# Late projections fed from the early ring and from weights loaded ahead, the gate product on GpSimd, and the step sizes one pair later

**Profile.** The page is one execution under the profiler, slowest core; times in us unless marked ns, Lnnn a source line. Parts: engine busy times, 40 slices in busy tenths (PEclk is TensorE's granted clock), DMA queues, the critical chain, the costliest instruction groups (busy, mean ns, idle before and its releaser), DMA issues. The chain is left out here.

```text
span 704.8 us, 8511 instructions; the slowest of 8 cores (695.1 to 704.8 us)
## 1 busy us (share of the span) xinstructions
PE 600.4 (85%) x2306; PEld 336.0 (48%) x2306; DVE 612.2 (87%) x1190; ACT 417.1 (59%) x1011; POOL 414.2 (59%) x190
## 2 busy tenths in 40 slices
PE   5979999999866687687598898898888679998997
PEld 5824444478643354343344444454454345454543
DVE  4999898749837999999999999999999999996722
ACT  2560113225337678777878888888888788761210
POOL 0180000021509989979879989989989989861100
PEclk9989999999986869988989999999999999999999
DMA  8131233147735006100000110200103200004401
GB/s 250 51 122 60 75 102 93 60 149 203 195 77 140 33 0 233 40 1 32 33 1 32 31 63 30 76 19 32 33 0 106 107 4 27 1 0 123 165 31 45
DMA packets 25624, 50.66 MB, mean 72 GB/s; under 512 B 5136, under 2 KB 13608, under 8 KB 25192
## 3 DMA queue, kind: packets, MB, share of 16 engines
q1 hardware_dynamic: 24712, 47.02, 21.8%
q10 hardware_dynamic: 864, 3.10, 1.5%
HBM read 48.18 MB, written 1.92 MB: 71 GB/s over the span
## 5 line engine op out<-in xcount | busy, mean ns | idle before, releaser
L988 POOL TENSOR_TENSOR drive<-du,raw_bc 128x1280 f32<-128x1280 f32 (+1 forms) x97 | 263.3, 2730 | 32.6 <-DVE pair L1026 21.0
L1026 DVE TENSOR_TENSOR_SCAN pair<-pair,drive 128x642 f32<-128x642 f32 x96 | 144.0, 1500 | 0.4 <-issue 0.4
L1156 PE MATMUL y_ps<-s4T,ident 128*128 128x320 f32 x256 | 91.1, 482 | 44.0 <-DVE s4T L1032 43.9
L900 ACT ACTIVATE pair<-span,a_par 128x320 f32<-128x320 f32 x256 | 124.9, 518 | 0.0
L638 PE MATMUL u_ps<-xnT,w_place 128*128 128x512 f32 (+1 forms) x352 | 114.6, 485 | 7.7 <-ACT raw_bc L299 5.2
L1156 PE MATMUL y_ps<-prod,ident 128*128 128x320 f32 x256 | 89.5, 475 | 21.4 <-DVE prod L1032 21.4
L891 ACT ACTIVATE warm_decay<-span,a_par 128x320 f32<-128x320 f32 x128 | 66.8, 522 | 44.9 <-DVE warm_decay L1020 44.9
L1156 PEld LDWEIGHTS y_ps<-s4T,ident 128*128 128x128 f32 x256 | 49.0, 205 | 90.0 <-DVE s4T L1032 70.9
L1098 PE MATMUL dt_ps<-xnT,w_g_sb 128*128 128x320 f32 x256 | 88.1, 455 | 0.0
L638 PEld LDWEIGHTS u_ps<-xnT,w_place 128*128 128x128 f32 x352 | 57.6, 193 | 61.8 <-issue 52.0
L988 POOL TENSOR_TENSOR w_place<-du,raw_bc 128x1280 f32<-128x1280 f32 x32 | 78.4, 2450 | 4.1 <-DVE pair L1026 3.7
(11 more groups left out here) (254 smaller groups left out, 889.5 us busy)
## 6 DMA issues: line engine op xcount, KB each, us to landing
w_place<-in_w_u SPq DMA_DIRECT2D x31, 512.0 KB, 4.0
w_g_sb<-in_w_g SPq DMA_DIRECT2D x16, 512.0 KB, 3.5
w_place<-in_w_out SPq DMA_DIRECT2D x4, 1280.0 KB, 9.6
w_place<-in_w_out SPq DMA_DIRECT2D x3, 1024.0 KB, 7.4
w_place<-in_rows ACTq DMA_DIRECT2D x4, 512.0 KB, 8.4
w_a_sb<-in_w_a SPq DMA_DIRECT2D x1, 2048.0 KB, 12.1
w_b_sb<-in_w_b SPq DMA_DIRECT2D x1, 2048.0 KB, 15.2
raw_bc<-bc_scr SPq DMA_DIRECT2D x8, 186.0 KB, 7.6
```

The costliest lines, as they stand in the source:

```text
L900: act.activation(by_state(p)[:, x, 1:], span[:, c % 2, step], ACT.Exp, scale=a_par[:, k:k + 1]).then_inc(fexp_ok, 1)
L988: pool.tensor_tensor(to, steps_u, rows, ALU.mult).then_inc(drive_ok, many)
L1026: dve.tensor_tensor_scan(states[p % 2], states[p % 2], drive[p % RING_U][:, 1], 0.0, ALU.mult, ALU.add).then_inc(scan_ok, 1)
L1156: mm = pe.matmul(y_ps, ident[:], prod[p % RING_C][:, x], start=False, stop=(n == N - 1 and x == PAIR - 1))
```

**Old kernel.**

| | us |
|---|---|
| time, median of 3 runs | 707.47 |
| lowest and highest run | 704.07, 715.28 |
| the profiled execution's own time | 706.55 |
| its span on the slowest core | 704.8 |
| spans of the 8 cores | 695.1 to 704.8 |

**Computes.**

```python
proj = hidden_states @ W_in.T                      # D = 2048 channels, then as many of gate
u, gate = jnp.split(proj, 2, axis=-1)
u = silu(causal_conv4(u) + conv_b)                 # depthwise, 4 taps
dt, Bm, Cm = jnp.split(u @ Wx.T, [R, R + N], axis=-1)   # R = 64, N = 16, each then rmsnorm
delta = softplus(dt @ Wdt.T + dt_bias)
state = exp(d_t * A) * state + (d_t * u_t) * B_t   # for each token, [D, N]
y_t   = einsum('bdn,bn->bd', state, C_t)
y = (ys + u * D_param) * silu(gate)
return y @ W_out.T
```

**Change tried.** Three things. (1) The late projections begin with chunks 14 and 15, whose weights still lie in the ring from the early part (RESIDENT); the next five (chunks 0 to 4, AHEAD) take weights loaded during the early part into the room of `c_bc`; the last nine use the ring. `chunk_of` renames the chunks everywhere in the late part. The broadcast loads of B and C (`load_bc`) are issued between the last weight loads and no longer after them, on the same queue. (2) ScalarE copies the gate's projection out of `g_ps` to `s_gate`, and GpSimd multiplies it by the sigmoid before the third drive of the next chunk. (3) `spans` of the next chunk run at state 10, before at state 8.

```diff
-MS_EARLY_AT, SQUARES_EARLY_AT, ROOTS_EARLY_AT, RMS_EARLY_BEFORE, BC_EARLY_AFTER = 4, 2, 4, 6, 11
+MS_EARLY_AT, SQUARES_EARLY_AT, ROOTS_EARLY_AT, RMS_EARLY_BEFORE, BC_EARLY_AFTER = 4, 2, 4, 6, 4
+RESIDENT, AHEAD = 2, 5
+        w_ahead = room_c[:, 0:AHEAD * KC * P].rearrange("p (r k t) -> p r k t", r=AHEAD, k=KC)
+        BEHIND = DC - RESIDENT - AHEAD
+        chunk_of = lambda kind, c: c if kind == EARLY else (c - RESIDENT) % DC
...
@@ -259,26 +264,35 @@
                 sp.wait_ge(s4_st, DMA * 4 * (x + 1))
                 sp.dma_start(s4_rows[heads[x], :], a["s4_scr"][heads[x], :]).then_inc(ks_ld[x], DMA)
 
-            for j in range(RING_W, 2 * DC):
+            for j in range(RING_W, DC):
                 load_wu(j)
                 if j == RING_W + 1:
                     sp.dma_start(w_x, a["w_x"]).then_inc(cst_ld, DMA)
-                if j == DC + RING_W:
+                for x in range(2):
+                    if j == S4_AFTER[x] + RING_W:
+                        store_s4(x)
+                        load_s4(x)
+                if j >= S4_AFTER[1] + RING_W:
+                    for r in range(2 * (j - S4_AFTER[1] - RING_W), min(2 * (j - S4_AFTER[1] - RING_W) + 2, AHEAD)):
+                        sp.dma_start(w_ahead[:, r], a["w_u"][r]).then_inc(wa_ld, DMA)
+            lo = 0
+            for r in range(BEHIND):
+
+                sp.wait_ge(u_mm, (DC - 2, DC + 1, DC + 2)[r] if r < RING_W else DC + AHEAD + r)
+                sp.dma_start(w_u[:, (DC + r) % RING_W], a["w_u"][AHEAD + r]).then_inc(wu_ld[(DC + r) % RING_W], DMA)
+                if r == 1:
                     sp.wait_ge(ln_tr, TXT_TILES + 1)
                     sp.dma_start(xs[:], a["rows"][WARM:WARM + P, :]).then_inc(res_ld, DMA)
-                if j == DC + BC_EARLY_AFTER:
+                if r == BC_EARLY_AFTER:
                     sp.wait_ge(ssm_ok, 1)
                     for g in range(STAGES):
                         stage_bc(sp, halves_of(ssmT[R:R + N])[:, :, BC_LATE:], ssmT[R + N:RBC, WARM + BC_LATE:], stage, g, st_ld)
                     sp.dma_start(halves_of(a["bc_scr"])[:, :, BC_LATE:], halves_of(ssmT[R:RBC, :])[:, :, BC_LATE:]).then_inc(keep["bc_st"], DMA)
-
-                for x in range(2):
-                    if j == S4_AFTER[x] + RING_W:
-                        store_s4(x)
-                        load_s4(x)
-            sp.wait_ge(keep["bc_st"], DMA)
-            for g, lo in enumerate(EARLY_FROM):
-                load_bc(sp, a["bc_scr"], keep["b_bc"], keep["c_bc"], slice(BC_LATE, WARM), lo, (*EARLY_FROM, N)[g + 1], keep["bc_ld"][g])
+                if r > BC_EARLY_AFTER:
+                    if r == BC_EARLY_AFTER + 1:
+                        sp.wait_ge(keep["bc_st"], DMA)
+                    for g in range(r - BC_EARLY_AFTER - 1, r - BC_EARLY_AFTER):
+                        load_bc(sp, a["bc_scr"], keep["b_bc"], keep["c_bc"], slice(BC_LATE, WARM), EARLY_FROM[g], (*EARLY_FROM, N)[g + 1], keep["bc_ld"][g])
 
         @block.scalar
         def _(act):
...
+            pool.wait_ge(u_mm, DC + RESIDENT + AHEAD)
             for n in range(SPREAD):
...
+            def project_late(c):
+
+                if RESIDENT <= c < RESIDENT + AHEAD:
+                    pe.wait_ge(wa_ld, DMA * AHEAD)
+                    weights = w_ahead[:, c - RESIDENT]
+                else:
+                    j = DC + c - RESIDENT - (AHEAD if c >= RESIDENT else 0)
+                    pe.wait_ge(wu_ld[j % RING_W], DMA * (j // RING_W + 1))
+                    weights = w_u[:, j % RING_W]
+                for m in range(KC):
+                    last = pe.matmul(late_ps[c % 4], weights[:, m, :], xsT[:, m, :], start=(m == 0), stop=(m == KC - 1))
+                last.then_inc(u_mm, 1)
...
                 need(pe, u_blend, c - 3)
-                project(DC + c, late_ps[c % 4], xsT[:])
+                project_late(c)
...
-        SPANS_AT, GATE_AT = 8, N - 1
+        SPANS_AT, GATE_AT, GATE_BEHIND = 10, N - 1, 4
...
@@ -871,9 +902,12 @@
             def gate_sigmoid(part, c):
                 if part == 0:
                     act.wait_ge(g_mm, c + 1)
+                    need(act, y_ok, c)
+                    act.copy(s_gate[:], g_ps).then_inc(g_cp, 1)
+                elif part == 1:
                     need(act, g_used, c)
                     act.activation(g_sig, g_ps, ACT.Exp, scale=-1.0).then_inc(g_act, 1)
-                elif part == 1:
+                elif part == 2:
                     act.wait_ge(g_act, 3 * c + 1)
                     act.activation(g_sig, g_sig, ACT.Ln, bias=one[:]).then_inc(g_act, 1)
                 else:
@@ -948,7 +982,7 @@
                         if n == 9:
                             diagonal(c + 1)
                     if n == GATE_AT - 2:
-                        for part in range(3):
+                        for part in range(4):
                             gate_sigmoid(part, c)
                     if k in copy_step:
                         unit_out(copy_step[k])
@@ -962,11 +996,18 @@
                 need(pool, drive_ok, N * (c - 1))
                 pool.tensor_tensor(du[:, c % 2], span[:, c % 2, both_steps], u_all[:, c], ALU.mult).then_inc(du_ok, 1)
 
+            def gate(c):
+                pool.wait_ge(g_cp, c + 1)
+                pool.wait_ge(g_act, 3 * (c + 1))
+                pool.tensor_tensor(s_gate[:], s_gate[:], g_sig, ALU.mult).then_inc(g_used, 1)
+
             for c in range(DC):
                 for n in range(N):
                     k = N * c + n
                     if n == 0:
                         pool.wait_ge(du_ok, c + 1)
+                    if n == GATE_BEHIND and c:
+                        gate(c - 1)
 
                     many = 1 if k < 2 else 2
                     if many == 2 and n % 2:
+            gate(DC - 1)
...
-            def gate(c):
-                dve.wait_ge(g_act, 3 * (c + 1))
-                need(dve, y_ok, c)
-                dve.tensor_tensor(s_gate[:], g_ps, g_sig, ALU.mult).then_inc(g_used, 1)
...
-                    if n == N - PAIR:
-                        gate(c)
...
                     need(pe, wdt_ld[c % 2], DMA * (c // 2))
-                    need(pe, g_used, c - 1)
+                    need(pe, g_cp, c - 1)
+                    need(pe, g_act, 3 * (c - 2) + 1)
```

More of the change, by code:

```diff
@@ L212, in front_part @@
         CST = 12
+        wa_ld = sem("wa_ld")
         res_ld, st_ld, spread = sem("res_ld"), sem("st_ld"), sem("spread")
@@ L345, in silu @@
                 for kind, c in pair:
-                    u = of_part(u_all[:, c], kind)
+                    u = of_part(u_all[:, chunk_of(kind, c)], kind)
                     act.wait_ge(u_conv[kind][c % 2], TAPS * (c // 2 + 1))
@@ L352, in warm_u @@
                 act.wait_ge(u_mm, DC + c + 1)
-                act.activation(raw[:, c, s4_warm], late_ps[c % 4], ACT.Identity, scale=second_half).then_inc(u_warm, 1)
+                act.activation(raw[:, chunk_of(LATE, c), s4_warm], late_ps[c % 4], ACT.Identity, scale=second_half).then_inc(u_warm, 1)
             def squares(kind):
@@ L571, in convolution @@
                     if kind == LATE:
+                        at = chunk_of(kind, c)
                         dve.wait_ge(u_warm, c + 1)
-                        dve.scalar_tensor_tensor(out=raw[:, c, s4_full], in0=late_ps[c % 4], scalar=first_half,
-                                                 in1=raw[:, c, s4_full], op0=ALU.mult, op1=ALU.add).then_inc(u_blend, 1)
+                        dve.scalar_tensor_tensor(out=raw[:, at, s4_full], in0=late_ps[c % 4], scalar=first_half,
+                                                 in1=raw[:, at, s4_full], op0=ALU.mult, op1=ALU.add).then_inc(u_blend, 1)
                     else:
@@ L582, in convolution @@
                     for c in pair:
+                        chunk = chunk_of(kind, c)
                         counter, at = u_conv[kind][c % 2], TAPS * (c // 2)
-                        tap, u = conv_w[:, c * TAPS + k:c * TAPS + k + 1], of_part(u_all[:, c], kind)
-                        r = of_part(raw[:, c, k:k + TOK], kind)
+                        tap, u = conv_w[:, chunk * TAPS + k:chunk * TAPS + k + 1], of_part(u_all[:, chunk], kind)
+                        r = of_part(raw[:, chunk, k:k + TOK], kind)
                         if step == 0:
@@ L588, in convolution @@
                                 dve.wait_ge(u_blend, c + 1)
-                            dve.tensor_scalar(u, r, tap, conv_b[:, c:c + 1], ALU.mult, ALU.add).then_inc(counter, 1)
+                            dve.tensor_scalar(u, r, tap, conv_b[:, chunk:chunk + 1], ALU.mult, ALU.add).then_inc(counter, 1)
                         else:
@@ L655, in wx @@
                 pe.wait_ge(u_act[kind], c + 1)
-                pe.matmul(ssm_ps[kind][0:RBC, 0:SIZE[kind]], w_x[:, RBC * c:RBC * c + RBC], of_part(u_all[:, c], kind),
+                chunk = chunk_of(kind, c)
```

(7 more changed lines are left out.)

**Estimate beforehand.** The prediction took VectorE to bound the scan, with TensorE and VectorE alternating in the late stage. Gains of 1 us (late stage) and 4.4 (gate), less 1.5 (later `du`), made some 4 us less: 703.5 us, from 695 to 712.

**After the run.** Change in run time: +3.2%.

The kernel became slower: 728.88 us (median of 4 runs, 728.82 to 729.01) against 707.12 us of the kernel before (median of 4), ratio 1.0323 with a 95% interval of 1.029 to 1.0355. That is some 22 us. Ratios are worked out from the fast runs and not from the medians, so a quotient of two medians can differ from them by up to 0.3 per cent.

The account below looks back on a forecast made before the run.

Parts of the forecast that it names:

- Broadcast loads ahead of weights: Late projections: loads of B and C queued before the last three weight loads add 2 us of new waits.
- Loading ahead: Late projections: loading weights early removes 1.5 us of weight waits and perhaps as much again of start-up, 3 us.
- the start-up: Late projections: part of the gain from early weights, perhaps as much again as the 1.5 us of weight waits.
- The gate: Scan: the product leaves VectorE, saving 0.40 us in each of 11 of 16 chunks, 4.4 us.
- `du` one pair later: Scan: a chunk's first drive ends about when VectorE asks for it, costing 0.1 us per chunk, 1.5 us.
- the adverse case of the prediction: Scan and late projections: GpSimd holds VectorE 0.7 us per chunk, last weights 6 us late, about 719 us; over 2% slower: 0.08.

**Why the prediction was wrong.**

**The main cause.** The kernel took 728.88 us and not the forecast 703.5, from two causes. The larger is in the scan: making the next chunk's step sizes one pair later, alone, took the kernel before from 708.42 to 722.0 us (ratio 1.0201), because GpSimd's first drive of a chunk then comes 0.43 us too late for VectorE, and this wait also drops TensorE's clock. The other is in the late projections: the front part with the broadcast loads of B and C among the weight loads, alone, took it to 717.6 us (1.0157), because the last weights come late. The gate product on GpSimd, alone, changed nothing that can be told from zero (0.9978). The three add to 3.4 per cent; the change measured 3.2.

**Broadcast loads ahead of weights: named, mis-sized.** The prediction gave them 2 us of new waits, 6 us at worst. TensorE waited 10.3 us for weights, the last load took 12.6 us to land where the median was 3.9, and the late projections ended 14.0 us later. The prediction set the landing of one broadcast load (7.6 us) beside that of one weight load (4.0); but each of the last three weight loads stood behind one more group of three broadcasts, the last behind nine, so the delays piled up. With the broadcasts behind the weights again the changed kernel fell from 728.88 to 718.97 us (from 1.0323 to 1.0165 of the kernel before), and the longest landing to 5.8 us. The Trainium skill, "DMA: Bandwidth & Descriptors", section "Queues, rings and completion order", says that on each DMA engine descriptors are consumed in ring order; the landing of 12.6 us behind nine broadcast loads, and of at most 5.8 us with none in front, agrees. Not all of it reached the time: before, TensorE had waited 5.9 us for its own sequencer where the scan's code begins, after only 1.8 us, and so 14.0 us became 9.6 (medians of the 8 cores: 14.2 us at the end of the late projections, 11.2 at VectorE's first operation of the scan).

**Loading ahead: forecast to gain 3 us, gained nothing.** With the broadcasts behind the weights, the waits for weights were 1.0 us against 1.5, and VectorE took the last late chunk no earlier (189.04 against 188.03 us, medians of the cores 187.2 and 187.1). The second half of those 3 us, the start-up, is no transfer's: with weights resident VectorE still waits 2.70 us for the second late chunk, as before.

**The gate: forecast to gain 4.4 us, gained nothing that can be told from zero.** With the gate alone moved the ratio was 0.9978 (0.9947 to 1.0009); a gain of 4.4 us would be 0.994, just outside. The prediction was right that `finish` gives the 0.40 us back where TensorE is late (0.77 us of wait in place of 0.38), and nearly right on the gate's time on GpSimd (0.86 us, forecast half of 2.11). It missed what happens in the other chunks: VectorE, now earlier, reaches the step sizes while GpSimd is still in a drive, and the operation takes 1.15 us and not 0.81. A chunk at full clock fell only from 25.89 to 25.81 us.

**`du` one pair later: the wait named, its size wrong, and the clock left out.** `du` is the product of step sizes and u that GpSimd makes ahead of a chunk's drives. The prediction saw that the first drive would then be ready just when VectorE asks, and put 0.1 us per chunk on it, 1.5 us in all. The wait was 0.43 us, in 13 chunks from 250 to 620 us with the later step sizes alone and in 14 from 230 to 660 in the changed kernel, 5.6 and 6.1 us. The term was too small because it took the first drive as a third of the 8.16 us of three, 2.72 us; that drive takes 2.90, and VectorE starts on it 0.13 us after its end. With both, there were 2.4 us to spare before and not 2.7, and the move took 2.9.

The step that failed outright is that the prediction stopped at this wait and left TensorE's clock out. With the waits, TensorE's idle stretch near a chunk's end grew, at one such place from 1.59 to 2.21 us (step sizes late in both kernels, without and with the wait for the drive); the sum behind it took 2.50 us in place of 1.34 (granted clock 0.50), and the next chunk 29.43 us in place of 25.88. The granted clock from 250 to 620 us was 0.89 with the later step sizes alone and 0.95 before. Taking nine tenths of `du` off GpSimd, with the step sizes still late, brought the ratio from 1.0201 down to 1.0032 (709.55 us); keeping `du` and filling TensorE's idle stretches with products of zero brought it to 1.0053 (710.32 us), with the clock at 0.99 and all waits for drives still there. Of the 13.6 us that the later step sizes cost, an estimate from the lengths of the chunks gives about 8 to the waits and about 6 to the clock. The two levels seen, 1.00 and 0.50, are those of the Trainium skill, "TensorE: Matmul & The Clock Gate", section "What's actually happening" (2.4 and 1.2 GHz).

**The range.** It ended at 712 us. Even the adverse case of the prediction, 719 us, only added stalls to each other, and the measured 728.88 us lies beyond it. Both real costs were amplified, one by a queue and one by the clock.

What stays open: with GpSimd relieved some 0.3 per cent remain, and the clock was 0.93, not 0.95. What keeps it there was not isolated. The same constant also moved some products with W_out by two states; that was not run apart from the rest, and it is within those 0.3 per cent, since that kernel has it too. Nor was it tried why the clock falls at some chunk ends and not at others with an idle stretch of 1.59 us.

**What to carry to other kernels.**

A load that is not urgent must not stand on the same queue ahead of one that is; ask for each urgent load how many bytes are in front of it, in sum, and not how long its neighbour takes. Before moving the producer of an input of another engine, count that engine's slack from the moment of its input (here 2.4 us, and the move took 2.9), and then look at what TensorE does during the new wait: a wait of 0.4 us that lengthens TensorE's idle stretch can cost about as much again through the clock, and at single places much more (29.43 us for a chunk of 25.88). Work taken off the bounding engine gains only if the operations behind it do not then run into another engine.

**What the runs showed of the hardware.**

An operation of VectorE whose inputs all lie in SBUF stretched to the end of GpSimd's running multiply. In the kernel with the gate alone moved, in the first chunk (the kernel before has the same 2.87 us there):

```profile
227.52 2.87 DVE L1017 SCALAR_TENSOR_TENSOR span<-span,sp_tmp 128x640 f32<-128x640 f32 x1
```
```profile
227.25 2.45 POOL L998 TENSOR_TENSOR w_place<-du,raw_bc 128x1280 f32<-128x1280 f32 x1
```

GpSimd ends at 229.70, VectorE at 230.39, 0.69 us later; where the operation took 1.15 us, it also ended 0.69 us after GpSimd (390.32 and 389.63). That is a little less than the operation's own time (0.81 us alone). The two did not share, one waited. The Trainium skill, "SBUF — State Buffer", section "SBUF: two separate sides", describes this as an exclusive lock on a pair of ports, held for a whole instruction by GpSimd or by a VectorE operation with two SBUF inputs; the 2.87 us agree. The scans and products of VectorE, which have an operand in PSUM, kept their times (1.50 and 0.82 us) beside GpSimd. The later step sizes have one advantage here: at state 10 GpSimd is idle when they run, and they took 0.804 to 0.815 us in all 16 chunks of the changed kernel.

GpSimd may pay in the same way. `du` of 64 columns took 0.89 us and of 640 columns 2.11, so its time does not shrink in proportion to the columns; both begin just after VectorE's scan of the step sizes, which has its inputs in SBUF and takes 0.82 us. A wait of GpSimd for this scan would account for most of the 0.89 us, but no run put the two apart.
